# The last stage's attention context in bank 6, in the columns of the queries, instead of bank 7

### Which function is being tuned?

```python
for c in range(6):                       # NUM_NOD
    q = ew[c, 0] * (nodes[in_q] @ We[eq] + be[eq])
    k = ew[c, 1] * (nodes[in_k] @ We[ek] + be[ek])
    v = ew[c, 2] * (nodes[in_v] @ We[ev] + be[ev])
    # 8 heads of 16 features
    ctx = softmax((q @ Wq[c]) (k @ Wk[c])^T / 4) (v @ Wv[c])
    nodes[c] = act_w[c] * (ctx @ Wo[c]) + q
out = x + layernorm(nodes[5]) * ln_g + ln_b
```

### What does the change do?

The matmuls of the context write columns 0 to 127 of bank 6 instead of bank 7, and the copy of the context reads them there. Ahead of the context TensorE now waits until the step's projection has been copied out (`d_v`) and until the node of the item of age 6 has been copied out (`d_node`); it no longer waits for the copy of the context before (`d_ctxn`), nor for the copy of a turned result (`e_fin`). The wait for that copy of the context stands ahead of the output projection instead, and the transpose of a finished result in bank 7 no longer waits for a copy of a context.

```diff
                 if (b := to_finish(at, 7)) is not None:
                     pe.wait_ge(s["d_node"], NI - NB + b + 1)
-                    pe.wait_ge(s["d_ctxn"], min(NI - NB + b + 2, NI))
                     if b >= 1:
                         pe.wait_ge(s["e_fin"], b)
                     pe.transpose(ps[:, 7, 384:512], nodesT[:, NODES, b, :], ident[:, :]).then_inc(s["e_T_ps"], 1)
...
                     if at(7) is not None:
                         pe.wait_ge(s["d_node"], at(7) + 1)
+                    if at(6) is not None:
+                        pe.wait_ge(s["d_ctxn"], at(6) + 1)
...
                     pe.wait_ge(s["d_pT_dve"], back + 1)
                     pe.wait_ge(s["d_pT_act"], back + 1)
-                    if back >= 1:
-                        pe.wait_ge(s["d_ctxn"], back)
-                    if (n := to_finish(at, 7)) is not None:
-                        pe.wait_ge(s["e_fin"], n + 1)
+
+                    if at(0) is not None:
+                        pe.wait_ge(s["d_v"], at(0) + 1)
+                    if at(6) is not None:
+                        pe.wait_ge(s["d_node"], at(6) + 1)
                     for u in range(2):
                         for j in range(4):
-                            last = pe.matmul(ps[32 * j:32 * j + 32, 7, 0:128],
+                            last = pe.matmul(ps[32 * j:32 * j + 32, 6, 0:128],
                                              v3[:, b, 128 * u + 32 * j:128 * u + 32 * j + 32],
                                              p3T[:, 2 * j + u, :], start=(u == 0), stop=(u == 1))
                     last.then_inc(s["d_pv_ps"], 1)
...
                     if i >= 2:
                         dve.wait_ge(s["d_o_ps"], i - 1)
-                    dve.tensor_copy(ctxn[:, i % 2, :], ps[:, 7, 0:128]).then_inc(s["d_ctxn"], 1)
+                    dve.tensor_copy(ctxn[:, i % 2, :], ps[:, 6, 0:128]).then_inc(s["d_ctxn"], 1)
```

### What does the profiler show before the change?

The page is one execution under the profiler, slowest core; times in us unless marked ns, Lnnn a source line. Parts: engine busy times, 40 slices in busy tenths (PEclk is TensorE's granted clock), DMA queues, the critical chain, the costliest instruction groups (busy, mean ns, idle before and its releaser), DMA issues. The chain is left out here.

```text
span 436.7 us, 10455 instructions
## 1 busy us (share of the span) xinstructions
PE 358.9 (82%) x3364; PEld 281.1 (64%) x3364; DVE 328.7 (75%) x1021; ACT 287.3 (66%) x1233; POOL 270.2 (62%) x224
## 2 busy tenths in 40 slices
PE   3559697979898979999526799999999999999871
PEld 1325363648887868888415577777777777777650
DVE  4678898985646887777661478888888888888875
ACT  2158796885244345555211589999999999999960
POOL 7958969610026667777661366666666666666673
PEclk9998898999998999999755589999999999999996
DMA  8905565300000000000000000000000000000000
GB/s 286 407 16 179 147 187 149 100 0 3 2 2 2 1 2 0 2 3 0 0 0 2 1 3 2 2 2 2 2 2 3 3 2 2 3 2 2 9 18 26
DMA packets 10901, 17.15 MB, mean 39 GB/s; under 512 B 736, under 2 KB 8032, under 8 KB 10720
## 3 DMA queue, kind: packets, MB, share of 16 engines
q1 hardware_dynamic: 10848, 16.49, 11.6%
HBM read 15.96 MB, written 0.52 MB: 38 GB/s over the span
## 5 line engine op out<-in xcount | busy, mean ns | idle before, releaser
L959 ACT ACTIVATE big_c<-ps,nmax 128x128 f32<-128x128 f32 x384 | 135.8, 367 | 19.8 <-DVE nmax L1305 19.8
L451 POOL TENSOR_TENSOR big_c<-big_c,rden 128x1024 f32<-128x1024 f32 x48 | 91.0, 1896 | 27.2 <-DVE rden L1318 27.2
L959 ACT ACTIVATION_READ_ACCUMULATOR big_c<-ps,nmax 128x1 f32 x384 | 78.8, 205 | 0.0
L1305 DVE TENSOR_REDUCE nmax<-ps 128x4 f32<-128x512 f32 x96 | 65.3, 681 | 3.7 <-PE ps L747 3.4
L845 ACT ACTIVATE big_c<-big_a,nmax 128x128 f32<-128x128 f32 x128 | 49.6, 389 | 15.0 <-DVE nmax L1027 14.7
L730 PE MATMUL ps<-ident,big_c 128*128 128x128 f32 x384 | 52.0, 279 | 7.0 <-ACT big_c L959 1.9
L730 PEld LDWEIGHTS ps<-ident,big_c 128*128 128x128 f32 x384 | 41.8, 142 | 19.0 <-issue 16.5
L459 POOL TENSOR_TENSOR big_b<-big_a,pair 128x256 f32<-128x256 f32 x48 | 29.4, 613 | 36.7 <-DVE big_a L1337 36.7
L527 PE MATMUL ps<-big_b,nodesT 128*128 128x512 f32 x64 | 35.9, 677 | 14.3 <-DVE big_b L1064 14.3
L1323 DVE COPY big_d<-ps 128x512 f32<-128x512 f32 x48 | 33.1, 689 | 13.2 <-PE ps L730 13.1
L747 PE MATMUL ps<-big_b,big_a 32*128 32x256 f32 x384 | 35.9, 441 | 4.8 <-issue 1.6
(11 more groups left out here) (174 smaller groups left out, 830.7 us busy)
## 6 DMA issues: line engine op xcount, KB each, us to landing
big_a<-in_fside SPq DMA_DIRECT2D x16, 512.0 KB, 4.4
wd<-in_wd SPq DMA_DIRECT2D x6, 512.0 KB, 5.8
wb<-in_wb SPq DMA_DIRECT2D x1, 2052.0 KB, 15.2
x_all<-in_x SPq DMA_DIRECT2D x1, 512.0 KB, 3.6
ctxT<-in_ctxT SPq DMA_DIRECT2D x1, 512.0 KB, 4.4
rows<-in_rows SPq DMA_DIRECT2D x1, 512.0 KB, 5.7
out<-wb SPq DMA_DIRECT2D x8, 64.0 KB, 1.6
wa<-in_wa SPq DMA_DIRECT2D x1, 320.0 KB, 4.8
```

Source lines behind the costliest of these rows:

```text
L451: pool.tensor_tensor(p3[:, i % 3, :, :], p3[:, i % 3, :, :], rden3[:, i % 2, :].unsqueeze(2).to_broadcast([T, H3, T]), ALU.mult).then_inc( ...
L959: act.activation(p3[:, i % 3, 4 * k + h, :], ps[:, bank, col:col + 128], ACT.Exp, bias=nmax3[:, i % 2, 4 * k + h:4 * k + h + 1], accum_out ...
L1305: dve.tensor_reduce(nmax3[:, i % 2, 4 * k:4 * k + 4].rearrange("p (j h) -> p j h", h=2), ps[:, 2 * pair:2 * pair + 2, 0:256].rearrange("p ...
```

### What were the times without the change?

| | before |
|---|---|
| median of 3 runs | 441.26 us (439.61 to 442.52) |
| the profiled execution | 438.53 us, span 436.7 us |
| granted TensorE clock, mean over the span | 0.929 |
| TensorE matmul busy | 358.9 us (82%) |
| VectorE busy | 328.7 us (75%) |
| ScalarE busy | 287.3 us (66%) |
| GpSimd busy | 270.2 us (62%) |

### What was expected?

The prediction took TensorE to bound the last stage at 3.64 us an item; 41 steps of 0.27 us add 11 us and the removed waits give nothing back: 441.3 + 11 = 452 us, likely between 446 and 457 us.

### What happened to the run time?

Slower: a run takes 3.2% more time than it did.

The kernel takes 453.98 us after the change (453.81 to 455.38, 4 runs) against 440.44 us before (438.52 to 442.52, 4 runs): a ratio of 1.032, 95% interval 1.0274 to 1.0366. It is slower by 13.5 us.

The account below looks back on a forecast made before the run.

Parts of the forecast that it names:

- the wait for the copy of the values: Ahead of the context in the last stage: this new wait comes last, the copy ending at 321.02.
- 41 longer steps of 0.27 us: Last stage: 43 steps have projection and context, the first few at lower clock are covered; 41 x 0.27 = 11 us.
- the size of the delay: Start of the context's matmuls in a steady step: about 321.06 instead of 320.79, 0.27 us later.
- the 0.04 us: Between the end of the value copy, 321.02, and the context's predicted start, about 321.06.
- the delay goes straight into the period: Steady step: the turn starts 0.13 us behind the context's end, so each step grows by the full 0.27 us.
- the rival by which the loss nearly vanishes: Exponentials set the turn's start, 0.2 us before it is idle: some 0.07 us a step left, about 444 us.
- TensorE's own work bounds the kernel before: Last stage: TensorE, busy 28.65 of 30 us and nearly alone in the chain of waits, sets 3.64 us an item.
- The removed waits and the tail: Two removed waits were long fulfilled in steady state; in the last steps the turn waits for ScalarE: nothing given back.
- The new wait ahead of the output projection: Next step's projection: the whole turn of 1.06 us covers its new wait for the context's copy.

Follow-up runs that it names:

- the run with `d_v` second: The kernel after with the waits for `d_v` and `d_node` ahead of the context exchanged; 449.85 us, 1.0182 of the kernel before.

### Why was the prediction right, and which of its steps missed?

The main cause: in bank 6 the context waits until VectorE has read the step's projections out of that bank, and this wait ended last in all steady steps. The period of an item rose from 3.64 to 3.96 us, and the stage took 12.98 us longer, of 13.5 us in all. With the two new waits put into the kernel before, context still in bank 7, it took 452.6 us, 1.024 of the kernel before; with the context in bank 6 and the values in bank 7, so that it waits for the copy of queries and keys alone, and with that wait on the matmul itself, it took 441.25 us, 0.9998 of the kernel before. With the same list of waits ahead of the context, bank 6 and bank 7 gave the same period, 3.91 us. So the wait makes the loss, and the bank does not.

The wait is for the values too, though the context overwrites only the columns of the queries. In every run here with the context in bank 6, it waits until VectorE has ended its reads of the step's projections in that bank, so whether the values need the wait is not shown.

- **The mechanism and the sum.** The prediction said 452 us, between 446 and 457, with the wait for the copy of the values as the one that comes last; measured were 453.98 us and that wait. It counted 41 longer steps of 0.27 us; the timeline has 41 intervals of about 3.96 us between turns, forty of them 0.32 us longer than before.
- **Missed: the size of the delay.** The prediction let the context start 0.04 us behind the copy, 0.27 us later than before. It starts 0.26 us behind the copy and, counted from the projections, 0.48 us later. In the trace three waits that were long fulfilled stood behind the one released last, two in a wait instruction (51 ns, ended at 330.72) and one in the record of the weight load (330.75): the weight load followed the copy (ended at 330.52) after 0.23 us. With the wait for the values on the matmul itself it followed after 0.06 us, and the kernel took 445.8 us instead of 454.0 (1.010 of the kernel before instead of 1.032). So of the 0.32 us a step, 0.20 hang on where the wait stands. The prediction gives no source for the 0.04 us. In the kernel before, that is the gap at which ScalarE's exponentials follow VectorE's maxima, a release of another engine and not one of TensorE.
- **Missed: that the delay goes straight into the period.** The context had about 0.16 us to spare: in the runs with a longer period, the period is the start of the context, counted from the end of the projections, plus 2.79 us. That sum reaches 3.64 us with a start at 0.85 us, and the context used to start at 0.69. With a start at 0.77 us the period stayed 3.64 us. The prediction named this slack, as 0.2 us, only in the rival by which the loss nearly vanishes, with the exponentials as what sets the turn. That mechanism was the right one, but the delay was larger than the slack. The two misses, 0.21 us too little and 0.16 us too much, nearly cancelled: that the sum came so close was luck.
- **Missed with it: that TensorE's own work bounds the kernel before.** It is busy 28.65 of 30 us and fills the chain, yet a delay of 0.08 us of the context cost nothing. ScalarE was busy 28.09 of the same 30 us, which the prediction passed over. The turn was released by ScalarE's last exponential, 0.11 us ahead of its weight load; the profile puts that gap down to "issue", and the trace has a wait instruction of 51 ns in it, from 321.45 to 321.50. The turn's only other wait, for GpSimd's normalized probabilities, had ended 1.3 us earlier. ScalarE in its turn waited 0.24 us in a step for VectorE's maxima, which follow the copies of the projections. So a chain through TensorE, VectorE and ScalarE set the step, and not TensorE's work alone. This is read from the traces; no run changed the exponentials themselves.
- **The removed waits and the tail.** The prediction gave them nothing. The last five intervals between turns sum to 17.83 us after and 17.75 before, so nothing came back.
- **The new wait ahead of the output projection.** The prediction held it covered by the turn. Two kernels with the same list of waits ahead of the context, one with it and one without, both had a period of 3.91 us.

### What carries over to other kernels?

Sharing a buffer can move a wait from where it was long fulfilled to where it ends last. To price it, add the time of the release to the end of the work that is waited for, and compare that with the start today. Then take off the slack of what comes next: the busiest engine need not be what sets the step. Where several waits stand ahead of one instruction, the one that is released last belongs on the instruction itself: here its place alone was worth 0.20 us a step, some 8 us of 454. Before a gap marked "issue" is taken for the engine's own, look for a release a tenth of a microsecond ahead of it.

### What did the runs show of the hardware?

A release of TensorE by VectorE took, from the end of the copy to the weight load in the steps shown, 0.06 us with the wait in the weight load's own record (the two runs with the wait on the matmul), 0.11 us with it in the wait instruction next to the weight load (the run with `d_v` second), 0.17 us as one of two in the first of two wait instructions (the new waits with the context in bank 7), and 0.23 us alone in the first of two (the kernel after). The medians over 42 or 43 steps of each trace are 0.054 (0.053 with queries and keys alone), 0.116, 0.177 and 0.222 us. So each wait instruction between the release and the load cost 0.06 to 0.11 us in these runs. Why the wait that stood alone was slower than the one in a pair is not settled. TensorE's busy time fell from 28.65 to 25.79 of 30 us, with a granted clock of 1.00 before and after.
